# Decoder attention on one core: from rounds of two jobs to stages with three jobs in flight, and biases joined to one row

## The chip, the cores and the metric

The kernel runs on 1 core of a Trainium2 chip. The metric is the device time of one execution in microseconds (us). The engines are PE (matmuls; PEld is its weight load), DVE (vector), ACT (scalar functions), POOL (GpSimd) and SP (queues DMAs). Each runs its own instructions in the order in which they stand; they meet by semaphores only.

## What is computed

Two post-norm decoder layers on x, 8 batches of 128 tokens of 128 numbers, with a context of 77 rows a batch, all in float32. The change touches the first two steps only:

```python
def _L0_attn_ref(x, Wq, Wk, Wv):            # 16 heads of 8
    q, k, v = x @ Wq.T, x @ Wk.T, x @ Wv.T   # split in heads
    attn = softmax(q k^T / sqrt(128))
    return attn @ v

def _L0_xattn_ref(q, k, v, Wq, bq, Wk, bk, Wv, bv, Wo, bo):
    # the same on q = x1 and k = v = ctx, with biases, softmax(q k^T / sqrt(8))
    return attn @ v @ Wo + bo

x = layernorm(x + _L0_attn_ref(x, ...))              # x1
x = layernorm(x + _L0_xattn_ref(x, ctx, ctx, ...))   # x2
x = layernorm(x + mixture_of_experts(x))             # then a windowed top-32 attention,
...                                                  # a plain attention, a quantised FFN
```

## The kernel before

A job is the self or the cross attention of a pair of batches; p is 0 or 1 within the pair, u the pair. There are eight jobs. The steps of a job, with the function and the engine:

- `project` and `project_values` (PE, L680 and L690 to L693): queries and keys are laid out so that head 4g + j sits in group g, rows 32j to 32j + 31, each number three times, for a sum of high and low bf16 parts. The matmuls are fp32, each two PE instructions in the trace. The biases of the cross values and of the output are matmuls of a row of ones (L693, L763).
- `keep_high` and `keep_high_values` (ACT, L1127, L1130, L1136) write the high parts; `split_self` and `low_values` (DVE, L1373, L1387), for cross `add_bias` on DVE (L1380) and a subtraction on POOL (L498), the low ones.
- `max_scores` (PE, L708) writes scores by query into banks 0 to 3, one for each j; `row_maxes` (DVE, L1394) takes the row maxima; `turn_maxes` (PE, L719) turns them, `lower_queries` (DVE, L1402) puts them into the query parts.
- `exp_scores` (PE, L734) writes scores by key into the same banks 0 to 3, `exps_of` (ACT, L1146) the exponentials; `low_probs` (POOL, L490, j 0 and 1) and `split_probs` (DVE, L1409, j 2 and 3) split them into a high part (the upper half of each word) and a low one.
- `weigh` (PE, L748 to L751): 16 heads by 4 products for each p.
- Division by the row sum, residual sum, statistics (DVE, L1419 to L1472), the power -1/2 (POOL, L482), `layernorm_apply` (DVE, L1365). Cross has a transpose (`turn`, L757), a copy (ACT, L1113) and the output projection (PE, L762, L763) between division and sum.

`rounds` calls one function per engine, `attention_round(s, c)`: first self pair 0 alone, then a hardware loop of three rounds with self pair t + 1 and cross pair t, then cross pair 3 alone. The order inside is written out by hand for each engine; in a joint round all projections and maxima of both jobs come first, then the exponentials and weighings of both. Banks 4 and 5 belong to self, 6 and 7 to cross (self keys use them too). The inputs of each pair are loaded by SP inside the loop, and POOL copies x2 to `x2_all` (L511), from where SP stores it for the experts. Behind attention PE turns x2 in two halves of four batches (L842) and multiplies by the router (L850).

At the start PE waits for the second half of the weights (`wa2_loaded`), ahead of which SP has queued two batches of x in both layouts, the first half of the weights and two batches of context.

## Time and profile before

| | us |
|---|---|
| median of 3 runs | 458.98 (457.58 to 459.45) |
| profiled execution | 457.7 |
| its span, first to last instruction | 455.9 |
| PE busy (3613 matmuls) | 291.5 (64%) |
| DVE busy | 320.1 (70%) |
| ACT busy | 168.7 (37%) |
| POOL busy | 185.9 (41%) |
| granted PE clock, mean | 0.658 |

A busy share is a mean over the whole span. 1.00 of the granted clock is 2.4 GHz, 0.50 is 1.2 GHz. A wait is told with the instruction that ended it; "issue" is time in which an engine waited for nothing that the profile shows.

### The profile page before, as it was taken

The numbers are of one execution on the slowest core, as the hardware profiler recorded it, in microseconds if no ns is written. First come the engines' busy times: TensorE is split into PE (matmuls) and PEld (weight loads), VectorE is DVE, ScalarE is ACT, GpSimd is POOL, SyncE is SP. The second block draws the span as 40 slices with busy tenths as digits, with TensorE's granted clock in tenths as the row PEclk, the third lists the DMA queues.
The fourth block names the chain that finished last, engine by engine and source line by source line (L and its number), as shares of the span: only waits on it lengthen the run. The fifth ranks groups of instructions, "written<-read, shape, count | busy, mean of one in ns | idle before, by whom it ended". The sixth has DMA issues, their size and how long they took to land.

```text
span 455.9 us, 10401 instructions
## 1 busy us (share of the span) xinstructions
PE 291.5 (64%) x3613; PEld 235.3 (52%) x3613; DVE 320.1 (70%) x1383; ACT 168.7 (37%) x316; POOL 185.9 (41%) x256
## 2 busy tenths in 40 slices
PE   0579599779868658269950576377866786575322
PEld 0458378559646546149850254356754575464001
DVE  0678777886886573875006546999999999636685
ACT  0334352253443331023320257356655564122341
POOL 5041372364344541077750414556655555101001
PEclk9958656755955755569995658666777665565555
DMA  7700000100010000024612000000000000000001
GB/s 282 241 14 12 20 4 13 30 12 12 0 30 0 23 1 24 1 57 143 185 61 93 0 1 3 1 2 2 1 0 0 0 0 1 0 1 0 1 0 46
DMA packets 13616, 15.01 MB, mean 33 GB/s; under 512 B 3663, under 2 KB 10425, under 8 KB 13459
## 3 DMA queue, kind: packets, MB, share of 16 engines
q1 hardware_dynamic: 12563, 12.75, 8.9%
q0 software_dynamic: 1024, 1.89, 1.4%
q8 instruction: 16, 0.26, 0.2%
q14 instruction: 13, 0.11, 0.1%
HBM read 11.18 MB, written 3.67 MB: 33 GB/s over the span
## 4 chain that ended last, share of the span: by engine, by line
DVE 39%; PE 30%; issue 13%; POOL 8%; ACT 4%; DMA 3%; SPq 1%; DVEq 1%; POOLq 0%; ACTq 0%
DVE hT L1757 11%; DVE best L1755 9%; PE bank L680 6%; POOL parts_all L490 5%; PE bank L893 4%; DVE self_max L1394 3%; PE bank L906 3%; PE bank L842 2%; PE bank L938 2%; DMA wa<-pack_a 1%; PE bank L763 1%; PE bank L762 1%; DVE h_max L1865 1%; DVE x_all L1684 1%; PE bank L748 1%
## 5 line engine op out<-in xcount | busy, mean ns | idle before, releaser
L1757 DVE MATCH_REPLACE8 hT<-best,hT 128x96 f32<-128x96 f32 x192 | 44.0, 241 | 0.0
L490 POOL TENSOR_TENSOR parts_all<-probs_odd 128x512 bf16<-128x512 f32 (+1 forms) x16 | 20.0, 1269 | 44.6 <-ACT probs_odd L1146 44.6
L1001 PE MATMUL bank<-wa,kept 128*96 128x128 f32 x64 | 13.5, 380 | 34.3 <-DVE kept L1767 34.3
L1755 DVE MAX8 best<-hT 128x8 f32<-128x96 f32 x192 | 32.9, 243 | 0.0
L680 PE MATMUL bank<-xT_in,wa 128*128 128x128 f32 x128 | 24.1, 374 | 10.5 <-DMA wa<-pack_a 10.5
L1146 ACT ACTIVATE probs_odd<-bank 128x512 f32<-128x512 f32 (+1 forms) x32 | 16.4, 596 | 34.2 <-PE bank L734 34.2
L1001 PEld LDWEIGHTS bank<-wa,kept 128*96 128x96 f32 x64 | 10.1, 173 | 36.5 <-DVE kept L1767 36.2
L538 POOL TENSOR_TENSOR rstd<-var,neg_half 128x4 f32<-128x4 f32 x8 | 8.2, 1031 | 50.5 <-DVE var L1678 50.5
L680 PEld LDWEIGHTS bank<-xT_in,wa 128*128 128x128 f32 x128 | 23.4, 287 | 10.5 <-issue 10.5
L1010 PEld LDWEIGHTS bank<-vw,hid 96*32 96x32 f32 x512 | 23.4, 155 | 8.6 <-ACT hid L1266 8.6
L1010 PE MATMUL bank<-vw,hid 96*32 96x17 f32 x512 | 24.3, 216 | 5.6 <-ACT hid L1266 5.6
L524 POOL DMA_INDIRECT uT<-xb_dram,pair x16 | 17.8, 1110 | 18.2 <-issue 17.6
L1409 DVE TENSOR_TENSOR parts_all<-probs_all 128x512 bf16<-128x512 f32 (+1 forms) x16 | 21.2, 1366 | 5.5 <-ACT probs_all L1146 5.5
L490 POOL TENSOR_TENSOR parts_all<-probs_all 128x512 bf16<-128x512 f32 (+1 forms) x16 | 22.2, 1408 | 6.2 <-ACT probs_all L1146 6.2
L1266 ACT ACTIVATE hid<-bank 96x512 f32<-96x512 f32 x16 | 9.3, 592 | 33.9 <-PE bank L1001 33.9
L587 POOL TENSOR_TENSOR parts_all<-best,probs_all 128x768 f32<-128x768 f32 x8 | 11.9, 1486 | 23.1 <-DVE best L1755 23.1
L1394 DVE TENSOR_REDUCE self_max<-bank 128x4 bf16<-128x512 f32 x32 | 19.9, 688 | 0.6 <-PE bank L708 0.6
L498 POOL TENSOR_TENSOR cross_qT<-q_full,cross_q_high 128x512 bf16<-128x512 f32 x8 | 9.1, 1157 | 25.8 <-ACT cross_q_high L1127 25.7
L1409 DVE TENSOR_TENSOR parts_all<-probs_odd 128x512 bf16<-128x512 f32 (+1 forms) x16 | 14.7, 960 | 6.6 <-ACT probs_odd L1146 6.6
L530 POOL DMA_INDIRECT y_dram<-k_all,pair x16 | 15.8, 987 | 7.2 <-issue 4.6
L893 PE MATMUL bank<-xbT,w_in 128*128 128x256 f32 x64 | 17.5, 421 | 1.9 <-ACT xbT L1198 0.9
L1666 DVE COPY k_all<-bank 128x256 f32<-128x256 f32 x8 | 3.4, 424 | 21.2 <-PE bank L906 21.2
(324 smaller groups left out, 1032.6 us busy)
## 6 DMA issues: line engine op xcount, KB each, us to landing
w_in<-w SPq DMA_DIRECT2D x16, 256.0 KB, 2.8
wb<-pack_b SPq DMA_DIRECT2D x1, 1405.5 KB, 9.2
y_dram<-x3T_all SPq DMA_DIRECT2D x2, 512.0 KB, 6.5
xb_dram<-x_all SPq DMA_DIRECT2D x16, 64.0 KB, 1.6
got_all<-y_dram SPq DMA_DIRECT2D x2, 512.0 KB, 4.3
wa<-pack_a SPq DMA_DIRECT2D x1, 776.0 KB, 6.2
wa<-pack_a SPq DMA_DIRECT2D x1, 641.5 KB, 4.5
xT_in<-x_cols SPq DMA_DIRECT2D x8, 64.0 KB, 1.9
```

Source lines behind the costliest of these rows:

```text
L490: g.tensor_tensor(p_low[at][j][0:K], probs[at][j][0:K], p_high[at][j][0:K], ALU.subtract).then_inc(S("probs01_ready"), 1)
L524: g.indirect_dma_start(out=xb_all[:, e, h, :], out_offset=None, in_=xb_dram, in_offset=bass.IndirectOffsetOnAxis(ap=pair[:, e, h:h + 1], a ...
L530: g.indirect_dma_start(out=y_dram, out_offset=bass.IndirectOffsetOnAxis(ap=pair[:, e, h:h + 1], axis=0), in_=yb_all[:, e, h, :], in_offset ...
L680: last = mm(bank[dst_bank][:, gi * width:(gi + 1) * width], w[:, gi * P:(gi + 1) * P], src[:], start=True, stop=True)
L893: last = mm(bank[2 + 2 * p + c // 2][:, (c % 2) * CAP:(c % 2 + 1) * CAP], w1_in[p][:, c * P:(c + 1) * P], xbT[p][:], start=True, stop=True)
L1001: last = pe.transpose(bank[3 + h][0:SEEN, i * P:(i + 1) * P], kept[p][:, 4 * h + i, :], ident)
L1010: last = mm(bank[5][32 * q:32 * q + 32, h * (HE + 1):(h + 1) * (HE + 1)], keptT[:, q // 2 * 4 + gi * 2 + q % 2, 32 * j:32 * j + 32], vw[p] ...
L1146: sc.activation((probs_all, probs_odd)[at][0:K, j * G * T:(j + 1) * G * T], bank[j][0:K, :], ACT.Exp, scale=SCALE[share.a]).then_inc(S("ex ...
L1394: v.tensor_reduce(maxes[a][p][:, :, 32 * j + MAXROW], bank[j][:, 0:G * K].rearrange("q (g k) -> q g k", g=G), AX.X, ALU.max).then_inc(S("m ...
L1409: v.tensor_tensor(p_low[at][j][0:K], probs[at][j][0:K], p_high[at][j][0:K], ALU.subtract).then_inc(S("probs23_ready"), 1)
L1755: step = v.max(best[p][:, r, i, :], src[:, i, :])
L1757: step = v.match_replace(work[p][:, i, :], best[p][:, r, i, :], src[:, i, :], TAKEN)
```

## The change

- The loop goes; all is written out. Eight jobs stand in the order self 0, 1, 2, cross 0, self 3, cross 1, 2, 3. Stage i calls `stage(z, x, y, w)` on each engine: w = job i is projected, y = job i - 1 has its maxima found, x = job i - 2 its exponentials and weighing, z = job i - 3 its end. There are eleven stages, the outer ones with some of the four missing.
- Scores for maxima use banks 0 and 1, scores for exponentials banks 2 and 3, two values of j at a time; banks 4 and 5 take projections and turned maxima of both kinds; 6 and 7, by turns, the weighed sums of a job with both p. Query, key and value parts have three sets of buffers.
- POOL splits the probabilities of j = 0, 1 and 2, DVE those of j = 3.
- Division, sums, variance and power handle both p in one instruction.
- bv @ Wo + bo is computed once (`find_output_bias`), turned into one row for all partitions and added to x1 by POOL after x1 has been turned; the bias matmuls of L693 and L763 go.
- All of x, in both layouts, and all of the context by columns are loaded at the start; all of x stands ahead of the second half of the weights. DVE writes x1 and x2 straight to where they stay.

The core of the diff:

```diff
+ORDER = [("self", 0), ("self", 1), ("self", 2), ("cross", 0), ("self", 3), ("cross", 1), ("cross", 2), ("cross", 3)]
+JOBS = [Job(i, a, u) for i, (a, u) in enumerate(ORDER)]
+def stages(stage):
+    known = [None] * 3 + JOBS + [None] * 3
+    for i in range(len(JOBS) + 3):
+        stage(*known[i:i + 4])
...
-    sp.dma_start(xT_in[0][:], x_cols[0]).then_inc(S("xT_loaded0"), 16)
-    sp.dma_start(xT_in[1][:], x_cols[1]).then_inc(S("xT_loaded1"), 16)
+    for b in (0, 1):
+        sp.dma_start(xT_all[:, b * T:(b + 1) * T], x_cols[b]).then_inc(S("xT_loaded"), 16)
     sp.dma_start(wa[:, 0:COLS_A["wq2"][0]], pack_a[:, 0:COLS_A["wq2"][0]]).then_inc(S("wa_loaded"), 16)
-    for p in (0, 1):
-        sp.dma_start(x_in[p][:], x_rows[p]).then_inc(S(f"x_loaded{p}"), 16)
-        sp.dma_start(cT_in[p][:], ctx_cols[p]).then_inc(S(f"cT_loaded{p}"), 16)
+    sp.dma_start(xT_all[:, 2 * T:TOK].rearrange("d (b t) -> d b t", b=B - 2), x_cols[2:B].rearrange("b d t -> d b t")
+                 ).then_inc(S("xT_more_loaded"), 16)
+    sp.dma_start(x_all[:], x_rows.rearrange("b t d -> t b d")).then_inc(S("x_loaded"), 16)
     sp.dma_start(wa[:, COLS_A["wq2"][0]:WIDTH_A], pack_a[:, COLS_A["wq2"][0]:WIDTH_A]).then_inc(S("wa2_loaded"), 16)
+    sp.dma_start(cT_all[:], ctx_cols.rearrange("b d c -> d b c")).then_inc(S("cT_loaded"), 16)
     sp.dma_start(wb[:], pack_b).then_inc(S("wb_loaded"), 16)
-    sp.dma_start(cT_all[:], ctx_cols.rearrange("b d c -> d b c")).then_inc(S("ctx_loaded"), 16)
-    sp.dma_start(c_all[:], ctx_rows.rearrange("b c d -> c b d")).then_inc(S("ctx_loaded"), 16)
-    sp.wait_ge(S("pool_consts"), 21)
+    sp.dma_start(c_all[:], ctx_rows.rearrange("b c d -> c b d")).then_inc(S("c_loaded"), 16)
+    sp.wait_ge(S("pool_consts"), 23)
     for h in (0, 1):
         sp.dma_start(y_dram[h * TOK:(h + 1) * TOK, :].rearrange("(p r) d -> p (r d)", p=P),
...
+    def low_probs(job, p):
+        for j in (0, 1, 2):
+            pool.wait_ge(S("exp_ready"), job.before(p) * 4 + (j + 1))
+            g.tensor_tensor(p_low[p][j][0:job.K], probs[p][j][0:job.K], p_high[p][j][0:job.K], ALU.subtract
+                            ).then_inc(S("probs012_ready"), 1)
...
+    def add_output_bias(c):
+        pool.wait_ge(S("x1_turned"), c.n(1))
+        g.tensor_tensor(c.both(x1_all), c.both(x1_all), out_bias[:].rearrange("q (b d) -> q b d", b=1)
+                        .broadcast_to([P, 2, D]), ALU.add).then_inc(S("x1_biased"), 1)
+    def stage(z, x, y, w):
+        if z and z.a == "self":
+            power(z)
+        if x:
+            low_probs(x, 0)
+        if w and w.a == "cross":
+            low_queries(w, 0)
+            low_queries(w, 1)
+            low_keys(w, 0)
+            low_keys(w, 1)
+        if z and z.a == "cross":
+            power(z)
+        if x:
+            low_probs(x, 1)
+        if w and w.a == "cross":
+            if w.u == 0:
+                pool.wait_ge(S("out_bias_ready"), 2)
+            add_output_bias(w)
...
+        if job.i:
+            last_job = JOBS[job.i - 1]
+            if (a, what) == ("self", "k"):
+                pe.wait_ge(S(f"{last_job.a}_v_done"), last_job.n(p))
+        if job.i > 1 and (a, what) == ("self", "k"):
+            pe.wait_ge(S("qm_ready"), JOBS[job.i - 2].done(p))
+        if (a, what) == ("self", "k"):
+            pe.wait_ge(S("xT_loaded"), 32)
+            if job.u:
+                pe.wait_ge(S("xT_more_loaded"), 16)
+        if (a, what) == ("self", "q"):
+            pe.wait_ge(S("self_k_ready"), job.n(p))
+        if (a, what) == ("cross", "q"):
+            pe.wait_ge(S("x1_copied"), job.n(p))
+        if (a, what) == ("cross", "k"):
+            pe.wait_ge(S("cross_q_full"), job.n(p))
+            pe.wait_ge(S("cT_loaded"), 16)
...
+    def exp_scores(job, p, j0):
+        if job.i + p + j0 > 0:
+            pe.wait_ge(S("exp_ready"), job.before(p) * 4 + j0)
+        if j0 == 0:
+            pe.wait_ge(S("qm_ready"), job.done(p))
+        for gi in range(G):
...
+    def weigh(job, p, j0):
+        if job.i > 1 and p + j0 == 0:
+            before = JOBS[job.i - 2]
+            pe.wait_ge(S("divided" if before.a == "self" else "cross_sum_done"),
+                       before.i + 1 if before.a == "self" else before.u + 1)
+        K = job.K
         for j in (j0, j0 + 1):
-            pe.wait_ge(S("probs01_ready" if j0 == 0 else "probs23_ready"),
-                       (share.attended(p) - 1) * 2 + (j - j0 + 1))
+            if j < 3:
...
+    def find_output_bias():
+        mm(bank[6][:, 0:1], A("bv2", 1), ones_row[0:1, 0:1], start=True, stop=True).then_inc(S("bv_turned"), 1)
+        pe.wait_ge(S("out_bias_ready"), 1)
+        mm(bank[7][:, 0:D], bv_col[:].broadcast_to([P, P]), A("wo"), start=True, stop=False)
+        mm(bank[7][:, 0:D], ones_row[:], A("bo", 1), start=False, stop=True).then_inc(S("bv_turned"), 1)
+    def stage(z, x, y, w):
+        if x:
+            exp_scores(x, 0, 0)
+        if y:
+            max_scores(y, 0, 0)
+        if z and z.a == "cross":
+            turn_attention(z)
+        if w:
             for p in (0, 1):
+                if w.a == "cross":
+                    turn_x1(w, p)
             for p in (0, 1):
+                project(w, "k" if w.a == "self" else "q", p)
+        if x:
+            exp_scores(x, 0, 2)
+        if z and z.a == "cross":
+            output_projection(z)
+        if y:
+            max_scores(y, 0, 2)
+        if w:
+            project(w, "q" if w.a == "self" else "k", 0)
+            project(w, "q" if w.a == "self" else "k", 1)
+        if x:
+            weigh(x, 0, 0)
+            exp_scores(x, 1, 0)
+        if y:
+            max_scores(y, 1, 0)
+        if w:
+            project_values(w, 0)
+            project_values(w, 1)
+        if x:
+            weigh(x, 0, 2)
+            exp_scores(x, 1, 2)
+        if y:
+            max_scores(y, 1, 2)
+        if x:
+            weigh(x, 1, 0)
+        if y:
+            turn_maxes(y, 0, w)
+        if x:
+            weigh(x, 1, 2)
+        if y:
+            turn_maxes(y, 1, w)
+        if w and w.i == 0:
+            find_output_bias()
+    pe.wait_ge(S("pool_consts"), 22)
...
+    def exps_of(job, p, j0):
+        K, m = job.K, job.before(p)
+        for j in (j0, j0 + 1):
+            act.wait_ge(S("scoresT"), m * 4 + (j + 1))
+            if job.i:
+                act.wait_ge(S("weighed"), (m - 2) * 4 + (j + 1))
+            sc.activation((probs_all, probs_odd)[p][0:K, j * G * T:(j + 1) * G * T], bank[2 + j % 2][0:K, :], ACT.Exp,
+                          scale=SCALE[job.a]).then_inc(S("exp_ready"), 1)
+    def stage(z, x, y, w):
+        if x:
+            exps_of(x, 0, 0)
+        if z and z.a == "cross":
+            act.wait_ge(S("attn2_turned"), z.u + 1)
+            sc.activation(a2T[:], z.sums[:, 0:2 * T], ACT.Copy).then_inc(S("a2_copied"), 1)
+        if w:
             for p in (0, 1):
+                if w.a == "cross":
+                    act.wait_ge(S("x1_turned"), w.n(p))
+                    sc.activation(x1T[p][:], bank[WORK[p]][:, 0:P], ACT.Copy).then_inc(S("x1_copied"), 1)
             for p in (0, 1):
+                keep_high(w, "k" if w.a == "self" else "q", p)
+        if x:
+            exps_of(x, 0, 2)
+        if w:
+            keep_high(w, "q" if w.a == "self" else "k", 0)
+            keep_high(w, "q" if w.a == "self" else "k", 1)
+        if x:
+            exps_of(x, 1, 0)
+        if w:
+            keep_high_values(w, 0)
+            keep_high_values(w, 1)
+        if x:
+            exps_of(x, 1, 2)
+        if w and w.i == 0:
+            act.wait_ge(S("bv_turned"), 1)
+            sc.activation(bv_col[:], bank[6][:, 0:1], ACT.Copy).then_inc(S("out_bias_ready"), 1)
+            act.wait_ge(S("bv_turned"), 2)
+            sc.activation(out_bias[:], bank[7][:, 0:D], ACT.Copy).then_inc(S("out_bias_ready"), 1)
     act.wait_ge(S("wa_loaded"), 16)
...
+    def split_probs(job, p):
+        dve.wait_ge(S("exp_ready"), job.before(p) * 4 + J)
+        v.tensor_tensor(p_low[p][3][0:job.K], probs[p][3][0:job.K], p_high[p][3][0:job.K], ALU.subtract
+                        ).then_inc(S("probs3_ready"), 1)
...
+    def stage(z, x, y, w):
+        if y:
+            row_maxes(y, 0, 0)
+        if z and z.a == "self":
+            layernorm_apply(z)
+        if w:
+            first_parts(w, 0)
+            first_parts(w, 1)
+        if x:
+            split_probs(x, 0)
+        if z and z.a == "cross":
+            cross_sum(z)
+        if y:
+            row_maxes(y, 0, 2)
+        if w:
+            second_parts(w, 0)
+            second_parts(w, 1)
+        if z and z.a == "cross":
+            row_stats(z)
+        if y:
+            row_maxes(y, 1, 0)
+        if w:
+            low_values(w, 0)
+            low_values(w, 1)
+        if x:
+            split_probs(x, 1)
+        if y:
+            row_maxes(y, 1, 2)
+        if z and z.a == "cross":
+            layernorm_apply(z)
+        if y:
+            lower_queries(y, 0)
+        if x:
+            divide(x)
+        if y:
+            lower_queries(y, 1)
+        if x and x.a == "self":
+            self_sum(x)
+            row_stats(x)
```

## Rows read from the trace of the kernel before

**Rows 1.** Busy time of every engine by stage of the span; PEclk is the granted clock.
```profile
core 0: us, PE busy (x) PEld busy (x) DVE busy (x) ACT busy (x) POOL busy (x), PEclk, DMA share, GB/s
...
10.50:33.00 22.50, 14.20 (x237) 12.21 (x237) 14.34 (x21) 8.58 (x15) 5.41 (x4) 0.74 0.43 143
...
71.00:108.90 37.90, 30.75 (x489) 25.36 (x489) 29.89 (x68) 15.21 (x32) 16.85 (x18) 0.64 0.06 16
...
147.00:176.10 29.10, 18.80 (x253) 14.70 (x253) 17.36 (x46) 8.12 (x18) 11.88 (x14) 0.62 0.04 10
```

**Rows 2.** The same view inside the second joint round.
```profile
71.00:76.00 5.00, 5.00 (x25) 5.00 (x26) 4.28 (x22) 1.55 (x2) 2.71 (x6) 0.53 0.09 26
76.00:86.00 10.00, 7.79 (x86) 6.34 (x85) 9.34 (x18) 4.62 (x11) 2.58 (x3) 1.00 0.00 0
86.00:109.00 23.00, 18.06 (x382) 14.12 (x382) 16.31 (x30) 9.04 (x21) 11.56 (x10) 0.50 0.08 21
...
97.00:98.00 1.00, 1.00 (x39) 0.89 (x36) 1.00 (x1) 0.00 (x0) 1.00 (x2) 0.50 0.00 0
```

**Rows 3.** Chain that ended last: start us, us, what.
```profile
4.02 6.25 DMA wa<-pack_a
10.51 5.63 PE bank L680 x32
...
33.04 6.21 PE bank L680 x32
```

**Rows 4.** Groups by line and shape, 10.5 to 177 us: count, busy us, mean ns.
```profile
L1394 DVE TENSOR_REDUCE self_max<-bank 128x4 bf16<-128x512 f32 x32 | 19.9, 688 | 0.6 <-PE bank L708 0.6
...
L1394 DVE TENSOR_REDUCE cross_max<-bank 128x4 bf16<-128x308 f32 x32 | 13.1, 478 | 1.5 <-PE bank L708 1.4
...
L1127 ACT ACTIVATE self_q_high<-bank,wa 128x512 bf16<-128x512 f32 x8 | 5.5, 687 | 2.9 <-PE bank L680 2.9
...
L482 POOL TENSOR_TENSOR self_rstd<-self_var_eps,neg_half 128x1 f32<-128x1 f32 x8 | 4.5, 580 | 3.9 <-DVE self_var_eps L1472 3.9
...
L498 POOL TENSOR_TENSOR cross_qT<-q_full,cross_q_high 128x512 bf16<-128x512 f32 x8 | 9.1, 1157 | 25.8 <-ACT cross_q_high L1127 25.7
...
L763 PE MATMUL bank<-wa,ones_row 1*128 1x128 f32 x16 | 6.3, 497 | 0.0
...
L693 PE MATMUL bank<-wa,ones_row 1*77 1x128 f32 x16 | 4.1, 343 | 0.0
```

**Rows 5.** Timeline of the first weighing: start us, us, engine, line, operation.
```profile
24.82 0.64 PE L734 MATMUL bank<-self_qT,self_kT 32*128 32x128 bf16 x16 [0.45 <-DVE self_qT L1402]
25.44 2.07 ACT L1146 ACTIVATE probs_odd<-bank 128x512 f32<-128x512 f32 x4 [7.00 <-PE bank L734]
```

**Rows 6.** Timeline at 55 to 59 us, splits alone and both at once.
```profile
55.65 1.04 POOL L490 TENSOR_TENSOR parts_all<-probs_odd 77x512 bf16<-77x512 f32 x1 [6.25 <-ACT probs_odd L1146]
...
56.57 0.69 DVE L1409 TENSOR_TENSOR parts_all<-probs_odd 77x512 bf16<-77x512 f32 x1 [1.07 <-ACT probs_odd L1146]
...
56.65 1.51 POOL L490 TENSOR_TENSOR parts_all<-probs_odd 77x512 bf16<-77x512 f32 x1
...
57.18 1.52 DVE L1409 TENSOR_TENSOR parts_all<-probs_odd 77x512 bf16<-77x512 f32 x1
```

**Rows 7.** Timeline of the last round, projections.
```profile
151.55 3.32 PE L680 MATMUL bank<-x1T,wa 128*128 128x128 f32 x16
...
154.71 2.06 PE L680 MATMUL bank<-cT_in,wa 128*128 128x77 f32 x16
```

**Rows 8.** Packets moved, 5 to 6 us and 11 to 12 us.
```profile
DMA packets 543, 0.33 MB, mean 328 GB/s; under 512 B 281, under 2 KB 518, under 8 KB 543
...
DMA packets 595, 0.27 MB, mean 266 GB/s; under 512 B 587, under 2 KB 587, under 8 KB 587
```

**Rows 9.** Timeline of the way out of attention.
```profile
176.05 1.11 PE L842 MATMUL bank<-wa,x_all 128*128 128x128 f32 x4
...
179.58 0.67 PE L842 MATMUL bank<-wa,x_all 128*128 128x128 f32 x2
```

More of the change, by code:

```diff
@@ L518, in _ @@
+            stages(stage)
+            pool.wait_ge(S("pool_consts"), 24)
             pool.wait_ge(S("y_zeroed"), 32)
@@ L1109, in _, with keep_high @@
             sc = nc.scalar
[L1111 to L1118 removed]
+            def keep_high(job, what, p):
+                a, n = job.a, job.n(p)
                 if a == "self":
```

627 lines of the change are left out of this document (192 added, 435 removed).

## The prediction, made blind

> **What bounds the kernel now.** I read the busy time by stage first. Attention runs from 10.5 us, where TensorE starts, to 176.05 us, where the last output projection is over and the first wide transposes start [rows 1, 3, 9]: 165.5 us for eight jobs (four pairs of batches, self and cross). The rest, 280 us, is not touched. A joint round of two jobs takes 37.9 us, 19.0 us a job. In it PE is busy for 30.8 us, DVE for 29.9 us, ACT for 15.2 us and POOL for 16.9 us [rows 1]: no engine is full, and a faster clock would shorten PE's part. Then I cut a round in three [rows 2]: projections at the lower clock with PE full (5 us), a middle with DVE at 93% (10 us), and 23 us in which PE is at 79% and DVE at 71%, all at 1.2 GHz (granted 0.50). In that last stretch the exponentials wait for scores, the splits for exponentials, and the weighing for splits. So the room is 19.0 us less what a full engine would need, 15.4 us on PE: at most 3.6 us a job at the present clock.
>
> **The prices.** One p of a pair is one batch. At the lower clock a self projection (k or q, both batches, 16 PE instructions) takes 3.1 to 3.3 us, at the upper one 1.9 to 2.1 us [rows 3, 7]. Scores for the exponentials: 16 matmuls in 0.64 us, first exponential 0.62 us after the first of them, then one each 0.49 us [rows 5]; PE can issue on after 0.35 us a half. Weighing half a batch is 32 matmuls at 39 a us, 0.85 us [rows 2]. Row maxima: 0.60 us each for self, 0.40 us for cross in a sequence (19.9 and 13.1 us of busy time over 32) [rows 4]. ACT's halves (L1127) take 0.7 us, POOL's cross query parts 1.15 us, the power 0.6 us [rows 4]. A split of probabilities alone takes 1.04 us on POOL and 0.69 us on DVE; where both run, each takes 1.5 us, since one waits for the other [rows 6].
>
> Two prices are told by the trace and by a page at once. The rows show that a POOL split that began inside a DVE split lasted 0.47 us longer, no more than what was left of DVE's, and that POOL's cross queries, which run beside row maxima, keep 1.15 us [rows 4, 6]. The Trainium skill, "SBUF — State Buffer", section "Who interferes with whom", says that the port pair is an exclusive lock, which a DVE operation with two SBUF inputs takes and a reduction or an operation with one SBUF input does not. By that rule the three POOL splits in a row pay for one DVE split and not for the maxima; if they paid throughout it would be the third rival below.
>
> **What is taken away and added.** (1) DVE gives 16 of 32 splits to POOL: at 0.7 to 1.5 us each DVE loses 11 to 24 us of 120, so about 13.5 us a stage with self work on it and 12 with cross. POOL gets three splits for each batch, one after the other: 3.1 us instead of 2.1. (2) The bias rows go: 16 instructions of L763 (6.3 us) and 16 of L693 (4.1 us) [rows 4], PE time of which only the rows of the final projection were waited for; once, 1.5 us for making the combined bias are put behind stage 0, and four POOL additions of 0.7 us sit behind the splits, where POOL has nothing due. (3) x2's copies on POOL and the small loads in the loop go; they were beside other work. (4) Ahead of the second weight transfer, for which PE waits at the start, now stand all of x in both layouts: 1792 packets of 512 B for 512 small ones before, +1280. At 543 to 595 small packets a us [rows 8] that is 2.1 to 2.4 us; by bytes alone (0.66 MB at 328 GB/s) 2.0 us. I take 2.1 us, ends 0 and 5 us (rows 8 hold mixed sizes). (5) Keys and queries share one bank a batch, so PE's query projection waits for DVE's key split, and the prologue is longer.
>
> **The stages.** There are eleven: stage i projects job i, finds maxima of i-1, weighs i-2, finishes i-3. I went through each in the order in which the four engines issue, with the prices above and 0.1 us for a hand-over. For stage 2, all self, at the lower clock, from PE's first instruction: half the scores of both kinds 0.6; keys 3.9; ACT's second key half 5.0, so that the exponentials of head rows 2 and 3 end at 6.1; queries, each behind a key split, 7.8; POOL's third split 6.6 and DVE's 7.1, maxima 8.35, query splits 9.7; weighing 8.65, next scores 9.0, exponentials 10.35; second weighing 11.15, scores 11.5, exponentials 12.85; DVE's split 13.6, last two maxima 14.85, turning them 15.45. That is 15.6 us; at the upper clock 13.2 us. DVE's own tail (division, lowered queries, sums, statistics) runs 2.9 us into the next stage and hides under its exponentials and key projection. A cross stage is longer: x1 turned, copied, queries projected by 5.4, bias added 6.4, ACT's half 7.15 and only behind it the exponentials of rows 2 and 3 (8.25); POOL's third split 8.75, then four cross parts (11.05, and 13.1 behind the keys' chain), then three splits 16.2, weighing, turn: 18.0 us. Where the x1 needed is made in the same stage (3 and 7) the power and the normalisation stand ahead of it: 21.4 and 20.0 us.
>
> Lower clock throughout: 12.7 (prologue), 12.75, 15.6, 21.4, 15.6, 18.0, 18.6, 20.0, 12.0, and 13.5 to the last output projection, sum 160.2 us. Upper clock throughout: 10, 10, 13.2, 19.8, 13.2, 17.6, 18.0, 19.0, 11.5, 13.3, sum 145.6 us. Against 165.5 us, less 2.1 us for the later start, that is a gain of 3.2 us or of 17.8 us. What was gained is thus mostly the cross stages' waits turned into others: five stages of the eleven still cost 18 us and more, and three drain or fill.
>
> **The clock.** In the joint rounds the mean of 0.64 means 28% of the time at 2.4 GHz; it rose behind 5 us of full PE and fell behind a stretch with PE nearly idle [rows 1, 2]. Now the fp32 projections of each stage are spread among other matmuls and the exponential part no longer stands alone. I take 40% of the way between my two sums: 3.2 + 0.4 x 14.6 = 9.0 us. Behind attention nothing is late: x2 is ready before PE has done its first wide transposes and router products, as now [rows 9].
>
> **The number.** The profiled execution took 457.7 us (span 455.9), the median of the runs shown is 458.98, 1.3 more. 457.7 - 9.0 + 1.3 = 450.0 us. Its own range, with the start at 0 to 5 us and the clock at 28 to 60%: 445 to 455.
>
> **Rivals.**
> - The upper clock holds through attention: 457.7 - 17.8 + 1.3 = 441.2 us. For it: PE held it for 10 us with only 78% busy [rows 2]. Against it: stages 3, 5, 6 and 7 have PE waiting for ACT and POOL for 1 to 3 us at a time. Chance 0.17. The Trainium skill, "TensorE: Matmul & The Clock Gate", section "HAM oscillation", says that a kernel whose PE never idles for long stays at full clock; the rows at 79% busy and 0.50 speak against a plain use of it here.
> - No overlap is won: each cross stage (3, 5, 6, 7) costs 2 us more than I have, because ACT, strictly in order, holds the second exponentials behind halves whose bias addition DVE has queued behind maxima. That is -8 us: 458 us. It would mean that three jobs are in flight in name only. Chance 0.11.
> - Slower: POOL's splits, three in a row and the last thing ahead of the weighing of the second batch, are held up by all of DVE's work and not only by its splits, at 1.5 us each instead of 1.04. In eight stages 3 x 0.46 us on the path are 11 us: 457.7 - 9.0 + 11.0 + 1.3 = 461.0 us. It decides from 9.0 / 24 = 0.37 us more, 1.41 us a split. For it: DVE is dense. Against it: the cross queries' 1.15 us beside maxima. Chance 0.15.
> - My forecast: 0.57.
>
> **Chances and range.** 0.5% (2.3 us) is about what a measurement of this kernel can tell from no change. Of the forecast's 0.57, 0.55 is faster than that; with the first rival 0.72 faster, 0.12 within, 0.16 slower. The range 440 to 461 reaches to both outer cases.
>
> **What would show it.** Behind the change the trace should have PE's first projection at 12.6 us; attention over 9 us earlier; stages of 14 to 16 us where self is projected and 17 to 21 us where cross is; POOL's splits at 1.04 to 1.5 us, mean near 1.15; DVE's busy time down by 11 to 24 us; a granted clock in attention of 0.7. Wrong would make it: a granted clock near 1.00 or at 0.5 all through, a start behind 15 us, or splits of 1.4 us.

## The result and the profile after

The changed kernel takes 460.64 us (median of 20 runs, 457.34 to 463.48) against 458.19 us of the kernel before beside it: ratio 1.0057, 95% interval 1.0039 to 1.0075. It is slower by a little over half a per cent; 450.0 us and "faster" were forecast. The profiled execution took 460.92 us with a span of 458.6 us, 2.7 us more than the span of before.

Attention now runs from 11.66 to 179.80 us, 168.1 us instead of 165.5; the part behind it takes 278.8 us instead of 279.9. So the change lost 1.2 us at the start, 2.6 us in the stages, and won 1.1 us behind. The last is within what that part varies by: none of the experiments below edits it, and it takes 277.7 to 281.7 us in the fourteen profiles. So the end of attention tells more of an edit than the end of one profiled execution. First the busy time by stage of the changed kernel (columns as in [rows 1]). The cuts are where the first scores of a stage's exponentials begin: the prologue (stages 0 and 1), stages 2 to 8, the end, and all of attention.

```profile
core 0: us, PE busy (x) PEld busy (x) DVE busy (x) ACT busy (x) POOL busy (x), PEclk, DMA share, GB/s
11.66:35.40 23.74, 18.84 (x119) 15.90 (x120) 11.80 (x21) 8.51 (x15) 0.00 (x0) 0.92 0.44 160
35.40:51.40 16.00, 14.66 (x238) 12.84 (x238) 11.58 (x19) 7.62 (x14) 6.17 (x6) 0.71 0.01 2
51.40:73.90 22.50, 17.75 (x240) 15.71 (x242) 14.55 (x29) 7.66 (x16) 12.11 (x12) 0.50 0.01 1
73.90:88.90 15.00, 13.92 (x238) 12.48 (x238) 13.26 (x29) 7.50 (x14) 6.80 (x7) 0.73 0.01 3
88.90:109.90 21.00, 18.41 (x238) 15.93 (x238) 17.25 (x29) 7.25 (x16) 11.60 (x12) 0.50 0.01 2
109.90:129.10 19.20, 16.10 (x246) 13.69 (x247) 12.87 (x29) 7.67 (x17) 12.10 (x12) 0.68 0.02 6
129.10:152.30 23.20, 14.85 (x240) 12.98 (x242) 16.08 (x29) 7.58 (x16) 11.60 (x12) 0.65 0.03 9
152.30:164.95 12.65, 10.42 (x206) 8.33 (x206) 9.16 (x23) 4.58 (x9) 7.19 (x7) 0.50 0.03 8
164.95:179.80 14.85, 9.97 (x173) 8.04 (x173) 7.19 (x15) 4.97 (x10) 7.37 (x7) 0.50 0.12 33
11.66:179.80 168.14, 134.92 (x1926) 115.91 (x1927) 113.74 (x216) 63.34 (x127) 74.92 (x75) 0.64 0.08 29
```

The kernel before had, over its attention:

```profile
10.50:176.05 165.55, 125.30 (x1952) 102.85 (x1953) 120.42 (x263) 62.34 (x129) 66.21 (x68) 0.65 0.10 30
```

DVE's work fell by 6.7 us and not by the 11 to 24 us forecast, though it has 16 splits less: the splits fell by 11.9 us, and one group of normalisations grew by 4.8 (both below). The long stages are 3, 5 and 7: 22.5, 21.0 and 23.2 us. What stage 5 spends its time on is told by the chain of waits (start us, us, what); some of its pieces between 88 and 110 us:

```profile
91.41 1.20 DVE max L1384 x2
92.61 1.66 DVE got_all L1358 x2
...
96.14 1.06 ACT probs_all L1137 x2
97.23 3.38 DVE parts_all L1397
100.60 1.22 DVE max L1384 x2
...
106.21 1.78 DVE parts_all L1397
```

The chain is DVE's queue: its splits (L1397) are 23.5% of that stretch, its maxima 18.2%, its normalisation (L1358) 7.5%. One split takes 3.38 us, nearly five times the 0.69 us that it takes alone [rows 6]. The timeline of the two engines says why:

```profile
96.79 1.04 POOL L468 TENSOR_TENSOR parts_all<-probs_all 77x512 bf16<-77x512 f32 x1 [2.61 <-ACT probs_all L1137]
97.79 1.15 POOL L473 TENSOR_TENSOR qT<-q_full,q_high 128x512 bf16<-128x512 f32 x1
98.90 1.16 POOL L473 TENSOR_TENSOR qT<-q_full,q_high 128x512 bf16<-128x512 f32 x1
...
97.23 3.38 DVE L1397 TENSOR_TENSOR parts_all<-probs_all 77x512 bf16<-77x512 f32 x1 [1.77 <-ACT probs_all L1137]
```

DVE's split begins inside a POOL split and ends 0.55 us after the third POOL instruction in a row (100.06). POOL itself loses nothing: 1.04, 1.15 and 1.16 us are its times alone. Stage 7 has the same at 140.42 us with 3.37 us. The train that holds these two is the third probability split and two cross query parts. By line and shape, 11 to 180 us (as [rows 4]), DVE's splits and normalisations, then POOL's splits:

```profile
L1397 DVE TENSOR_TENSOR parts_all<-probs_all 77x512 bf16<-77x512 f32 x4 | 9.4, 2353 | 7.6 <-ACT probs_all L1137 7.6
L1358 DVE TENSOR_SCALAR got_all<-y_sum,self_mv,self_rstd 128x128 f32<-128x128 f32 x8 | 7.6, 992 | 0.1
L1397 DVE TENSOR_TENSOR parts_all<-probs_odd 77x512 bf16<-77x512 f32 x4 | 5.2, 1300 | 5.6 <-ACT probs_odd L1137 5.6
L1397 DVE TENSOR_TENSOR parts_all<-probs_odd 128x512 bf16<-128x512 f32 x4 | 5.0, 1261 | 5.4 <-ACT probs_odd L1137 5.4
L1397 DVE TENSOR_TENSOR parts_all<-probs_all 128x512 bf16<-128x512 f32 x4 | 4.5, 1117 | 3.8 <-ACT probs_all L1137 3.8
...
L468 POOL TENSOR_TENSOR parts_all<-probs_odd 128x512 bf16<-128x512 f32 (+1 forms) x24 | 25.9, 1105 | 6.3 <-ACT probs_odd L1137 6.2
L468 POOL TENSOR_TENSOR parts_all<-probs_all 128x512 bf16<-128x512 f32 (+1 forms) x24 | 24.5, 1040 | 61.1 <-ACT probs_all L1137 61.1
```

DVE's 16 splits take 24.1 us, 1.51 each; the 32 of before took 36.0, 1.13 each (11.9 + 9.4 + 8.5 + 6.2 us in the same view). The normalisation behind self attention, a vector operation with one tensor input, took 0.35 us in the kernel before:

```profile
L1365 DVE TENSOR_SCALAR x<-y_sum,self_mv,self_rstd 128x128 f32<-128x128 f32 x8 | 2.8, 346 | 1.8 <-POOL self_rstd L482 1.8
```

Now it takes 0.99 us, since POOL's train of splits runs beside it. The maxima (0.69 and 0.47 us) are as in [rows 4]. So what stayed on DVE got longer beside POOL's trains.

### The profile page after: what moved, and what is told of

It is laid out like the page before. It is cut to its first block, busy times and chain, and to the rows that moved or that the text cites. A ratio compares the mean times of both kernels' runs of the same rounds, so it can differ in the third digit from the quotient of the medians.

```text
span 458.6 us, 9906 instructions
## 1 busy us (share of the span) xinstructions
PE 303.0 (66%) x3586; PEld 250.6 (55%) x3587; DVE 313.5 (68%) x1335; ACT 169.9 (37%) x314; POOL 193.6 (42%) x262
## 4 chain that ended last, share of the span: by engine, by line
DVE 46%; PE 29%; issue 9%; ACT 7%; DMA 4%; POOL 3%; SPq 0%; DVEq 0%; ACTq 0%; POOLq 0%
DVE hT L1698 11%; DVE best L1696 9%; PE bank L677 7%; PE bank L890 4%; DVE parts_all L1397 4%; DVE max L1384 3%; PE bank L903 3%; PE bank L727 2%; PE bank L839 2%; DMA wa<-pack_a 2%; DVE got_all L1358 2%; PE bank L935 2%; POOL parts_all L468 2%; ACT probs_all L1137 1%; ACT probs_odd L1137 1%
## 5 line engine op out<-in xcount | busy, mean ns | idle before, releaser
L1384 DVE TENSOR_REDUCE max<-bank 128x4 bf16<-128x512 f32 (+1 forms) x64 | 34.4, 580 | 2.4 <-PE bank L702 2.2
L677 PE MATMUL bank<-x_all,wa 128*128 128x128 f32 x128 | 25.2, 375 | 13.7 <-DMA wa<-pack_a 11.7
L677 PEld LDWEIGHTS bank<-x_all,wa 128*128 128x128 f32 x128 | 23.0, 277 | 15.1 <-issue 12.2
L750 PE MATMUL bank<-v_high,parts_all 128*128 128x9 bf16 (+1 forms) x256 | 29.6, 168 | 0.0
L751 PE MATMUL bank<-v_low,parts_all 128*128 128x9 bf16 (+1 forms) x256 | 29.6, 168 | 0.0
L1137 ACT ACTIVATE probs_all<-bank 128x512 f32<-128x512 f32 (+1 forms) x32 | 17.2, 588 | 32.2 <-PE bank L727 32.2
L468 POOL TENSOR_TENSOR parts_all<-probs_odd 128x512 bf16<-128x512 f32 (+1 forms) x24 | 25.9, 1105 | 6.3 <-ACT probs_odd L1137 6.2
L750 PEld LDWEIGHTS bank<-v_high,parts_all 128*128 128x128 bf16 (+1 forms) x256 | 26.0, 102 | 0.0
L751 PEld LDWEIGHTS bank<-v_low,parts_all 128*128 128x128 bf16 (+1 forms) x256 | 26.0, 102 | 0.0
L1397 DVE TENSOR_TENSOR parts_all<-probs_all 128x512 bf16<-128x512 f32 (+1 forms) x8 | 13.9, 1735 | 11.5 <-ACT probs_all L1137 11.5
L577 POOL TENSOR_TENSOR parts_all<-best,probs_all 128x768 f32<-128x768 f32 x8 | 11.9, 1486 | 22.4 <-DVE best L1696 22.4
```

What stands on the lines that cost most here:

```text
L468: g.tensor_tensor(p_low[p][j][0:job.K], probs[p][j][0:job.K], p_high[p][j][0:job.K], ALU.subtract).then_inc(S("probs012_ready"), 1)
L677: last = mm(bank[WORK[p]][:, gi * width:(gi + 1) * width], w[:, gi * P:(gi + 1) * P], src, start=True, stop=True)
L750: mm(out_h, p_low[p][j][0:K, gi, :], job.v_high(p)[0:K, h, :], start=False, stop=False)
L751: last = mm(out_h, p_low[p][j][0:K, gi, :], job.v_low(p)[0:K, h, :], start=False, stop=True)
L1137: sc.activation((probs_all, probs_odd)[p][0:K, j * G * T:(j + 1) * G * T], bank[2 + j % 2][0:K, :], ACT.Exp, scale=SCALE[job.a]).then_inc( ...
L1384: v.tensor_reduce(maxes[p][:, :, 32 * j + MAXROW], bank[j % 2][:, 0:G * job.K].rearrange("q (g k) -> q g k", g=G), AX.X, ALU.max).then_inc ...
```

## The experiments

My theory: POOL in a train holds DVE, and DVE's in-order queue is the path. The rivals: the serial chain through x1 in stages 3 and 7 (a job's self sum is normalised, turned and projected within one stage), the clock, the start, and the new form of the bias.

Each ratio is to the kernel before, run beside it, with its 95% interval. Points are hundredths of that ratio, against the 1.0057 of the changed kernel; one point is 4.6 us, and a difference of two such ratios is uncertain by 0.3 to 0.6 points.

**1. POOL lets DVE's first split pass.** One wait on POOL, ahead of its cross query parts:

```diff
                 if w and w.a == "cross":
+                    if x:
+                        pool.wait_ge(S("probs3_ready"), x.done(0))
                     low_queries(w, 0)
```

> One wait added to the changed kernel: where cross is projected, POOL begins the cross query parts only once DVE has done its split of the first batch. Theory A (the split on DVE stands blocked behind a train of three POOL operations, 3.38 us instead of 0.69 at 97.23 and 140.42, 1.15 us elsewhere, and DVE's whole queue with it): those two splits fall to about 1.15 us, stages 5 and 7 get 2 us shorter each, the kernel 3 to 4.5 us faster than the changed one, so about 0.998 of before (changed: 1.0057). Rival B (DVE's delay is hidden, the stage goes by PE at 1.2 GHz): the splits fall but the time stays at 1.004 to 1.007.

458.17 us, ratio 1.0002 (0.9972 to 1.0031), 0.55 points below the changed kernel. The same place of the trace:

```profile
96.72 1.04 POOL L468 TENSOR_TENSOR parts_all<-probs_all 77x512 bf16<-77x512 f32 x1 [2.61 <-ACT probs_all L1139]
98.39 1.15 POOL L473 TENSOR_TENSOR qT<-q_full,q_high 128x512 bf16<-128x512 f32 x1 [0.63 <-DVE parts_all L1399]
...
97.16 1.15 DVE L1399 TENSOR_TENSOR parts_all<-probs_all 77x512 bf16<-77x512 f32 x1 [1.76 <-ACT probs_all L1139]
```

POOL waits 0.63 us and DVE gets 2.2 us back. Stage 5 falls from 21.0 to 18.8 us and stage 7 from 23.2 to 21.7. The clock differed too: stage 5 was granted 0.59 for 0.50. Run 4 below is the control: there the stage had 0.58, the split at 97.25 us still took 3.37, and the stage 21.0 us. A wait added to one engine made the other faster: the hold is shown as a cause. The gain, 2.5 us, is under the 3 to 4.5 expected.

**2. POOL lets the normalisation pass.** One wait behind the power, ahead of POOL's train:

```diff
                 if z and z.a == "self":
                     power(z)
+                    pool.wait_ge(S("x1_ready"), z.n(1))
```

> One wait added to the changed kernel: after the power of a self job POOL begins the splits only once DVE has written x1. Theory A (the two normalisations of 0.35 us take 1.05 us each because POOL's splits hold the port first, and in stages 3 and 7 x1 stands at the head of the stage): they fall to 0.35 us, PE's wait for x1 in stages 3 and 7 (3.6 us each) gets 1.2 to 1.4 us shorter; POOL's first splits start 0.7 us later, which is hidden in these stages. 2 to 3 us in all, ratio to before about 1.000. Rival B: POOL's later start is given back at the weighing in stages 4 and 5, ratio 1.004 to 1.007.

458.35 us, ratio 0.9998 (0.9968 to 1.0028), 0.59 points less.

```profile
L1359 DVE TENSOR_SCALAR got_all<-y_sum,self_mv,self_rstd 128x128 f32<-128x128 f32 x8 | 2.4, 341 | 0.1
```

0.34 us each, as before the change, while the cross splits keep their long ones (2.35 us mean). Stage 3 is 21.8 us and stage 7 22.7: the serial chain is still there, 0.4 to 0.7 us shorter. The 2.7 us of the medians are in the range expected.

**3. All self jobs ahead of all cross jobs.** No stage then makes the x1 that it projects.

```diff
-        ORDER = [("self", 0), ("self", 1), ("self", 2), ("cross", 0), ("self", 3), ("cross", 1), ("cross", 2), ("cross", 3)]
+        ORDER = [("self", 0), ("self", 1), ("self", 2), ("self", 3), ("cross", 0), ("cross", 1), ("cross", 2), ("cross", 3)]
```

> Only the order of jobs is changed: self 0 to 3, then cross 0 to 3. No stage then normalises the x1 that the same stage turns and projects. Theory C (stages 3 and 7, at 22.5 and 23.2 us the longest, are long because the power, the normalisation and the turn stand in series ahead of the cross projection, with PE idle for 3.6 us): PE's idle time there goes, the stages fall to the 19 to 21 us of the other cross stages, 4 to 7 us in all, ratio to before 0.991 to 0.998. Rival B (the length comes from the cross work on ACT, DVE and POOL alone, and from blocked splits): under 1.5 us, ratio 1.003 to 1.008.

453.29 us, ratio 0.9877 (0.9846 to 0.9909), 1.80 points below the changed kernel and faster than the kernel before; more than the 0.991 to 0.998 expected. Stages 2 to 7:

```profile
33.80:49.80 16.00, 14.66 (x237) 12.69 (x237) 11.56 (x19) 7.72 (x14) 6.16 (x6) 0.71 0.01 2
49.80:67.00 17.20, 16.09 (x236) 14.38 (x236) 14.86 (x29) 7.51 (x14) 6.80 (x7) 0.60 0.00 1
67.00:85.30 18.30, 16.08 (x240) 13.83 (x242) 14.32 (x29) 7.28 (x16) 12.04 (x12) 0.59 0.01 3
85.30:103.10 17.80, 14.58 (x239) 12.53 (x238) 12.88 (x28) 7.28 (x16) 12.01 (x12) 0.69 0.01 2
103.10:123.20 20.10, 15.19 (x239) 13.06 (x239) 15.79 (x29) 7.25 (x16) 11.59 (x12) 0.67 0.01 2
123.20:144.20 21.00, 15.99 (x244) 13.91 (x245) 14.91 (x29) 7.63 (x17) 11.62 (x12) 0.66 0.02 6
```

110.4 us for six stages that took 116.9. TensorE's waits for x1 ahead of turning it, four with 8.3 us in all in the changed kernel, are gone from the trace. (Stage 2 also began 1.6 us earlier than in the changed kernel, which the order of jobs does not touch, and the six stages had 0.65 of the clock for 0.62: whether the second is a cause or follows was not tried.) The two splits of 3.4 us are still there (at 111.4 and 131.3 us) in the two stages of 20.1 and 21.0 us, so this gain is another one than that of run 1.

**4. Filling TensorE's gap.** 36 matmuls that nobody reads ahead of the turning of x1 in stages 3 and 7:

```diff
+            def fill(job, n):
+                for i in range(n):
+                    mm(job.sums[:, 144:256], ident_bf[:], ident_bf[:, 0:112], start=True, stop=True)
...
+                    if w.a == "cross" and z and z.a == "self" and z.u == w.u:
+                        fill(x, 36)
```

> 36 matmuls of 112 columns whose results nobody reads are put on PE ahead of the turning of x1 in stages 3 and 7, where it stands idle for 3.6 us. Theory D (the granted clock of 0.50 in stage 3 comes from that pause, and the clock sets the stage): the clock rises in stages 3 and 7 (0.50 and 0.65 now), the projections (3.4 to 3.8 us for 16 instructions) fall to 2.0 to 2.2 us, 3 to 5 us in all, ratio to before 0.995 to 0.999. Rival B (PE is not what the stage waits for): the clock rises or not, and the time stays within 1 us, ratio 1.004 to 1.007.

457.47 us, ratio 0.9982 (0.9951 to 1.0013), 0.75 points less. In stage 3 the changed kernel had TensorE idle for 3.52 us ahead of x1 and then the whole stage at 1.2 GHz (granted 0.50). With the fill:

```profile
54.79 2.17 PE L764 MATMUL bank<-ident_bf 128*128 128x112 bf16 x21
...
58.13 1.95 PE L677 MATMUL bank<-x1T,wa 128*128 128x128 f32 x16
```

The query projection takes 1.95 us in place of 3.62, and the stage 20.0 us in place of 22.5. The next stage gives 1.45 us back: 16.5 us at 0.60 in place of 15.0 at 0.73. Stage 7 goes from 23.2 to 21.9 us.

The mean clock of the stage does not explain this. In runs 1, 9 and 10, which have no fill and the same idle stretch of 3.5 us, stage 3 was granted 0.65 to 0.66 and still took 21.6 to 22.7 us. Their query projection took 3.40 to 3.62 us, and the upper clock came only behind it. In no profile without the fill does that projection in stage 3 take less than 3.40 us. So the idle stretch costs in itself and by the lower clock at the projection that follows; that the whole stage was at 1.2 GHz in the changed kernel is not shown to come from it.

**5. Runs 1 to 3 together.** Each of them alone was worth 0.55, 0.59 and 1.80 points.

> Three edits in one: all self jobs ahead of all cross jobs, POOL's cross query parts behind DVE's probability split, POOL's split train behind the normalisation. Alone they gave 0.9877, 1.0002 and 0.9998 of the kernel before, against 1.0057 of the changed kernel: -1.80%, -0.55%, -0.59%. Theory A (each takes another delay of the path away, so they add): 0.976 to 0.981, about 448 us. The long DVE splits (3.37 us) go from stages with cross queries and the normalisation takes 0.60 us a pair. Rival (the order already took away the serial stages in which those delays were on the path, so nothing or little adds): 0.985 to 0.990, about 453 us. No change of the clock is expected: 0.65.

448.48 us, ratio 0.9787 (0.9734 to 0.9841). The sum of the three is 2.94 points, measured are 2.70: the gains add within their uncertainty, and the rival's 0.985 to 0.990 lies outside the interval. They are three different delays of one path.

**6. The weights ahead of x.** SP's queue, on top of run 5:

```diff
             sp.dma_start(wa[:, 0:COLS_A["wq2"][0]], pack_a[:, 0:COLS_A["wq2"][0]]).then_inc(S("wa_loaded"), 16)
+            sp.dma_start(wa[:, COLS_A["wq2"][0]:WIDTH_A], pack_a[:, COLS_A["wq2"][0]:WIDTH_A]).then_inc(S("wa2_loaded"), 16)
             sp.dma_start(xT_all[:, 2 * T:TOK].rearrange("d (b t) -> d b t", b=B - 2), x_cols[2:B].rearrange("b d t -> d b t")
                          ).then_inc(S("xT_more_loaded"), 16)
             sp.dma_start(x_all[:], x_rows.rearrange("b t d -> t b d")).then_inc(S("x_loaded"), 16)
-            sp.dma_start(wa[:, COLS_A["wq2"][0]:WIDTH_A], pack_a[:, COLS_A["wq2"][0]:WIDTH_A]).then_inc(S("wa2_loaded"), 16)
```

> The same three edits, and the second half of the weights queued on SP ahead of the rest of x. If the start behind all of x is a cost of its own: TensorE starts at 10.5 us instead of 11.7, and the time is 1.2 us (0.25%) less than that of the combination without it, 0.974 to 0.979. Rival: the start is earlier but x then arrives later than stage 1 or the residual sums need it, or the clock gives it back, and the time is within 0.3 us of the other.

445.20 us, ratio 0.9715 (0.9663 to 0.9768), 3.3 us below run 5; the two intervals overlap. I had expected 1.2 us, the difference to the start of before. But in the kernel before small loads also stood ahead of those weights; with only the first half of the weights and two batches of x in columns ahead of them TensorE starts at 8.2 us instead of 11.6. About all of it reached the end.

**7. The same in the changed kernel alone.**

> The changed kernel with one edit: SP queues the second half of the weights ahead of the rest of x. Theory A (the load order is a cost of its own, and all of it stands on the path): TensorE starts near 8.2 us instead of 11.7, and the time falls by 3.3 us as in the combination (448.48 to 445.20), to 0.998 of the kernel before. Rival (in the combination the self jobs came first, so that cross input was not needed early; here the later x or the stages behind give it back): 1.003 to 1.006.

455.78 us, ratio 0.9978 (0.9943 to 1.0013), 0.79 points below the changed kernel, as the first theory had it, and outside the rival's 1.003 to 1.006. TensorE's first projection, at 11.66 us in the changed kernel, begins here at 7.96 us (timeline):

```profile
7.96 3.75 PE L677 MATMUL bank<-x_all,wa 128*128 128x128 f32 x16 [7.96 <-DMA wa<-pack_a]
```

**8. The same in the kernel before.**

> The kernel before, with the same edit: the second half of the weights queued on SP behind the first, ahead of the small loads of x and the context. It has no pipeline of three jobs. If TensorE's start is all that it changes: start near 8.2 instead of 10.5 us, 2.3 us less, 0.995 of the kernel before. If the joint rounds or the clock take it back: 1.000. What the combinations win over this kernel is then what the pipeline of three itself is worth, about 445.2 against 456: 2.4%.

456.41 us, ratio 0.9975 (0.9946 to 1.0004). TensorE starts at 8.3 us, 2.2 us earlier, and attention ends 1.5 us earlier (174.59 for 176.05). The interval includes no change, so by time alone it is inconclusive; by the trace the load order is a matter apart from the pipeline.

**9. The biases as rows again, in the changed kernel.**

```diff
-                    mm(out_v, cT_all[:, b, :], A("wv2"), start=True, stop=True).then_inc(S("cross_v_proj"), 1)
+                    mm(out_v, cT_all[:, b, :], A("wv2"), start=True, stop=False)
+                    mm(out_v, ones_row[0:1, 0:CTX], A("bv2", 1), start=False, stop=True).then_inc(S("cross_v_proj"), 1)
...
-                    last = mm(c.sums[:, 256 + p * D:256 + (p + 1) * D], a2T[:, p * T:(p + 1) * T], A("wo"), start=True, stop=True)
+                    out_o = c.sums[:, 256 + p * D:256 + (p + 1) * D]
+                    mm(out_o, a2T[:, p * T:(p + 1) * T], A("wo"), start=True, stop=False)
+                    last = mm(out_o, ones_row[:], A("bo", 1), start=False, stop=True)
...
-                if w and w.i == 0:
-                    find_output_bias()
```

> The changed kernel with the two biases as rows on TensorE again (8 fp32 rows behind the values of cross, 8 behind the output projection) and without the combined bias: no turning and multiplying of it in stage 0, no addition on POOL. Theory (the rows were beside other work, and POOL's addition of 1.18 us holds DVE): within 1 us of the changed kernel, 1.003 to 1.008 of the one before. If the row form was worth its TensorE time (16 rows of 0.26 to 0.4 us, about 5 us): 1.015. If the combined bias costs more than it saves (1.2 us on POOL in four stages, turns in the prologue): 1.000.

459.88 us, ratio 1.0028 (0.9995 to 1.0061). Its interval overlaps that of the changed kernel: inconclusive alone. The profiles tell two opposite things. The prologue takes 19.3 us in place of 23.7. From the start of stage 2 to the end of attention it is 148.2 us (30.35 to 178.54) in place of 144.4 (35.40 to 179.80): the rows were not hidden, the combined bias wins 3.8 us there and loses as much at the start.

**10. Two splits on POOL and two on DVE, as before the change.**

```diff
-                for j in (0, 1, 2):
+                for j in (0, 1):
                     pool.wait_ge(S("exp_ready"), job.before(p) * 4 + (j + 1))
...
-                dve.wait_ge(S("exp_ready"), job.before(p) * 4 + J)
-                v.tensor_tensor(p_low[p][3][0:job.K], probs[p][3][0:job.K], p_high[p][3][0:job.K], ALU.subtract
+                for j in (2, 3):
+                    dve.wait_ge(S("exp_ready"), job.before(p) * 4 + (j + 1))
+                    v.tensor_tensor(p_low[p][j][0:job.K], probs[p][j][0:job.K], p_high[p][j][0:job.K], ALU.subtract
```

> The changed kernel with the probability splits two on POOL and two on DVE for each batch, as before, and nothing else. Theory A (it is the order in which POOL's train and DVE's split meet, not the share, that costs): POOL's train is one split shorter, so DVE's first split in stages 5 and 7 waits 1.0 us less, but DVE has 16 more splits of 0.69 to 1.15 us in a queue that sets the end of the stage: 1.006 to 1.015 of the kernel before, DVE busy about 14 us more. Rival (the fault is having moved a split to POOL, where it takes 1.04 us instead of 0.69 and blocks DVE as long): 0.998 to 1.003.

456.57 us, ratio 0.9963 (0.9929 to 0.9996), 0.94 points below the changed kernel. My theory for this run, 1.006 to 1.015, missed; it is the rival's sign, a little beyond its range. Stages 2, 5 and 7 take 15.0, 19.6 and 21.3 us in place of 16.0, 21.0 and 23.2. The splits by line and shape:

```profile
L1398 DVE TENSOR_TENSOR parts_all<-probs_odd 77x512 bf16<-77x512 f32 x8 | 9.0, 1160 | 4.1 <-ACT probs_odd L1137 4.1
L1398 DVE TENSOR_TENSOR parts_all<-probs_odd 128x512 bf16<-128x512 f32 x8 | 7.5, 979 | 3.0 <-ACT probs_odd L1137 3.0
L1398 DVE TENSOR_TENSOR parts_all<-probs_all 77x512 bf16<-77x512 f32 x8 | 7.0, 909 | 5.6 <-ACT probs_all L1137 5.6
L1398 DVE TENSOR_TENSOR parts_all<-probs_all 128x512 bf16<-128x512 f32 x8 | 6.3, 825 | 2.5 <-ACT probs_all L1137 2.5
```

32 splits on DVE take 29.8 us where 16 took 24.1: the second 16 cost 5.7 us, 0.36 us each, and POOL is rid of 16 of 1.05 us. That is what the forecast's "DVE loses 11 to 24 us" was really worth.

**11. Runs 6 and 10 together.** The wait of run 1 here is for DVE's second split.

> The combination of the order, the two waits of POOL and the early weights (445.20 us, 0.9715), with the probability splits two on POOL and two on DVE. In the changed kernel that alone gave -0.94% (1.0057 to 0.9963). Theory A (that gain was again the train of three in front of a waiting DVE, which the two waits of POOL have already cut): within 1 us of 0.9715. Rival (the third split on POOL is itself on the path of the weighing, where two engines in parallel end sooner): it adds, 0.962 to 0.966, about 441.5 us, although DVE is busy 10 to 14 us more.

442.72 us, ratio 0.9665 (0.9621 to 0.9710), 0.50 points below run 6, between the two expectations, whose ranges both reach into the interval. Whether a part of run 10's gain was the hold that the two waits remove already is thus not shown.

**12. Run 11 with the biases as rows.**

> The kernel of the run before it in this call, with the biases as rows on TensorE again and no combined bias. If the single row pays once nothing else is in the way: slower than that run by 1 to 3 us (16 rows of 0.26 to 0.4 us on TensorE). If it doesn't pay, as in the changed kernel (1.0028 against 1.0057): faster by 0 to 1.5 us, as stage 0 ends sooner and POOL's 4 additions of 0.84 to 1.18 us are gone.

439.68 us, ratio 0.9597 (0.9555 to 0.9640), 3.0 us below run 11 on the same chip; the intervals overlap a little, as do the times (437.97 to 441.85 and 440.78 to 445.39). More than the 0 to 1.5 us expected. It is the fastest version, 4.0% below the kernel before and 3.7% below run 8 (439.68 against 456.41), which has the early weights but not the pipeline. Where the 3.0 us come from is open. In the profiles attention ends at 161.88 us in both versions, and the 3.6 us between their spans lie behind it (281.7 and 278.1 us), where the two programs are the same. Within attention there is a gain in the prologue and an equal loss behind it. TensorE of run 11, where the combined bias is made, and of run 12 at the same place:

```profile
18.70 0.38 PE L779 MATMUL bank<-ones_row,wa 1*128 1x1 f32 x2
...
19.76 0.53 PE L782 MATMUL bank<-wa,ones_row 1*128 1x128 f32 x1
...
20.86 3.78 PE L680 MATMUL bank<-x_all,wa 128*128 128x128 f32 x16
...
25.11 2.78 PE L680 MATMUL bank<-x_all,wa 128*128 128x128 f32 x16
```

```profile
18.69 2.05 PE L676 MATMUL bank<-x_all,wa 128*128 128x128 f32 x16
...
21.44 2.05 PE L676 MATMUL bank<-x_all,wa 128*128 128x128 f32 x16 [0.38 <-DVE kT L1360]
...
159.71 0.79 PE L773 MATMUL bank<-wa,ones_row 1*128 1x128 f32 x2
...
161.15 0.79 PE L773 MATMUL bank<-wa,ones_row 1*128 1x128 f32 x2
```

The bias stands 2 us in the way, and the projections behind it fell to the lower clock (3.78 and 2.78 us for 2.05). Stage 2 begins at 33.0 us in run 11 and at 28.8 us in run 12. From there to the end of attention run 12 takes 4.2 us more (133.1 for 128.9), 1.9 of them at the last output projection, where the rows stand on the path (158.98 to 161.88 us; in run 11 from 160.87).

That the bias causes the fall of the clock is argued and not shown. For it: in all ten profiles of kernels that make the combined bias the projection behind it takes 3.4 to 3.8 us, and in the two of the pipeline without it (runs 9 and 12) 2.05 us.

## Why the prediction was wrong

- **Start** (forecast 12.6 us, ends 0 and 5 us for the delay): 11.66 us. The sign was right, the size 1.2 us where I took 2.1. (By bytes it would have been 2.2 us and not 2.0: the context packets taken away are 308 B, so 0.71 MB are added.) The queue was worth more in the other direction: 3.7 us of TensorE's start, by moving one transfer (run 7).
- **Stages** (forecast 14 to 16 us with self projected, 17 to 21 with cross): self 16.0 and 15.0; cross 22.5, 21.0, 19.2 and 23.2. At the granted clock of each stage, between my lower and upper sums, I get 20.9 for the prologue and 14.6, 21.4, 14.5, 18.0, 18.4, 19.7, 12.0 and 13.5 for the rest: 152.9 us. Measured 168.1, so 15.2 us were missing from the stage sums, most of it in stages 5 and 7 (3.0 and 3.5) and the prologue (2.9). (The prediction speaks of five stages of 18 us and more; its own sum at the lower clock has four.)
- **The step that failed** is the price of DVE's work beside POOL. I read from [rows 6] that the two engines exclude each other, and made POOL alone pay for it; the third rival too lets POOL pay. DVE's splits were put down at 0.7 to 1.5 us. The runs show POOL's splits at 1.05 us mean (forecast "near 1.15") and DVE's at 1.51, up to 3.38, with the normalisation at 0.99 for 0.35. It shows in runs 1, 2 and 10: 0.55, 0.59 and 0.94 points, which are 2.5, 2.7 and 4.3 us, in part the same time. The Trainium skill, "SBUF — State Buffer", section "Who interferes with whom", has the rule that would have asked the question: issue order decides which of the two blocks. The trace agrees for the first of POOL's three instructions, inside which DVE's split began. It does not for the other two: they began 0.56 and 1.67 us behind the split (97.79 and 98.90 against 97.23 us) and were served first. The prediction also left out that section's exception: it names tensor_scalar among the operations that can take the shared pair with one tensor input. The normalisation is one, and the trace agrees with 0.99 us for 0.35.
- **The cross stages with the x1 of their own** (forecast 21.4 and 20.0 us): the chain was seen, and 1.1 us too short in stage 3 and 3.2 in stage 7, where the long split stands too. What I never asked is whether it need be in one stage: run 3 takes 1.80 points off by the order of jobs alone.
- **The bias** (forecast: 16 rows are PE time that nobody but the final projection waits for, 1.5 us for making the combined one). Making it was sized too small: the prologue is 4.5 us shorter without it in run 9, and stage 2 begins 4.2 us earlier in run 12, of which 2 us are the work itself. Leaving the rows out won more than forecast: 3.8 and 4.2 us between stage 2 and the end of attention. So the two nearly balance, and most of the prologue's missing 2.9 us is this term. POOL's additions take 1.07 us each where I had 0.7. By the medians the whole edit loses 1.3 us (0.29 points, run 9, within the uncertainty) and 3.0 us (run 12, of which the profiles show nothing in attention).
- **The clock** (forecast 40% of the way, 0.7): 0.64, as before. By time share I was too high. But much of the upper clock came in the prologue (0.92), where my sums differ most, so it explains none of the miss: the 152.9 us above are 1.4 us less than the 154.4 us that the forecast comes to with 40%. That the rival with the upper clock through did not come true is clear: stages 3 and 5 were granted 0.50, the second with TensorE busy for 18.4 of 21.0 us. The prediction's "stretch with PE nearly idle" is not in the rows that it names; the trace of the kernel before has it at 84 to 85 us (0.12 us busy, the clock fell at 86.0).
- **Behind attention** "nothing is late": right; the 1.1 us less are within what that part varies by.
- **The slower rival** (461.0 us, chance 0.15) names nearly the measured time and the right two engines, but the wrong one as the loser: POOL's splits are 1.05 us and not 1.5. The number agrees by luck, the mechanism does not.

Runs 1, 2 and 10 would add up to 9.5 us if their gains did not overlap, and in part they do; the combined bias explains most of the prologue's 2.9. So at least some 3 us of the 15.2 stay open, and each gain is itself uncertain by 1.5 us or so. They are small terms in all stages (0.5 to 1.4 us in stages 2, 4, 6, 8 and the end). Hand-overs of more than 0.1 us and maxima in a queue that is never empty are my guess; no run took them apart.

## What to carry to other kernels

Before work is moved from one of two engines that exclude each other, price both sides of the hold: lay out which instructions will be queued back to back on one and what is due on the other at that moment. A train of three short instructions can hold a short one until it takes five times its own length, and a wait that lets the short one pass costs its engine 0.6 us and wins 2.2. In a pipeline of jobs, look first for the stage in which a job needs what the same stage makes; reordering the jobs was worth more than any edit within a stage. And a single setup piece that replaces many small ones stands in the open, at the start: here it cost about what it saved behind.
